# Layer 0's expert weights, a block at a time: from copies out of a resident table to one transfer from DRAM

## The chip, the cores and the metric

The kernel runs on one NeuronCore of a Trainium2 chip. Its engines work side by side, each through its own list of instructions, and wait for each other on semaphores: TensorE (PE, with its weight loads PEld), VectorE (DVE), ScalarE (ACT), GpSimd (POOL) and SyncE (SP), which here issues most DMA transfers and computes nothing. Sixteen DMA engines move the data. The metric is the device time of one execution in microseconds (us), the median of several runs; smaller is better.

## The reference, cut to what matters

Two layers, each with a gated cross-attention of 4,096 tokens (32 sequences of 128, width 128) to a context of 77 keys each and then a gated mixture of 8 experts, of which each token takes 2. The change touches the experts of layer 0:

```python
x_MD = x.reshape(M, Dd)
h_NM2H = jnp.einsum('md,ndh->nmh', x_MD, Wl1) + bl1[:, None, :]
a_NMH, b_NMH = (h_NM2H[..., :H], h_NM2H[..., H:])
y_NMD = jnp.einsum('nmh,nhd->nmd', jax.nn.silu(a_NMH) * b_NMH, Wl2) + bl2[:, None, :]
y_MD = jnp.einsum('mn,nmd->md', ew_MN, y_NMD)
```

`Wl1` is 8 experts of 128 x 512 numbers in float32, 256 KB each. `ew_MN` has two numbers that are not zero in each token's row, so only the two experts that a token chose have to be computed for it.

## The kernel before, in words

**Stages.** Attention 0 (32 sequences), the experts of layer 0, attention 1 (64 half sequences), the experts of layer 1. `order` (L364) writes one list of tasks, `plan`, by hand; every engine walks through it and does its own part of each task, in this order and no other. The tail of a stage is woven into the beginning of the next.

**Routing.** During attention 0 each token's row is scattered to `x_rows` in DRAM, where each expert has a region. Tables made on the chip say for each block of 128 rows where it begins (`row_of`) and which expert it has: `expert_of` holds the expert's number times 512, `bias_at` the number times 128. Layer 0 has 71 blocks (`BLOCKS[0]`), the first 33 known from five of the eight groups of tokens, the rest later.

**A block of layer 0** goes through these tasks, two steps or so apart (`expert_steps`, L302):

- `fetch`: SyncE reads the block's first row into a register (`row_register`, L806, its load is L807) and issues a transfer of 72 KB from `x_rows` into one of eleven places, `x_norm` or `x_far` (L869). It waits until the `up` matmuls of the block eleven before have read the place. Fetches run ten blocks ahead (`AHEAD`). Those of blocks 6 to 9 also wait for the last matmuls of attention 0 (`pv`), as their places lie over its buffers.
- `turn`: TensorE transposes the rows (L1174), ScalarE copies them out of PSUM as `xb` (L1379). ScalarE reads the expert into a register (L759) and copies half of its weights, 128 x 256, from the resident table `up0` into one of four places of `block_w` (L1386); VectorE does the same with the other half (L1783).
- `up`: TensorE multiplies: four matmuls, each in two passes of float32, hence 8 records (L1185). ScalarE makes `gate` of one half (L1396).
- `hide`: VectorE makes `hidden` of the other half and `gate` (L1791). Both PSUM banks of `up` are then free for the block after the next.
- `down`, `store`: TensorE multiplies with the second weights (L1205), VectorE adds the bias (`y_sb`, L1807), ScalarE issues the store to `y_list` (L1405).

The table `up0` is loaded in attention 0, one expert in each of eight steps (`expert`, 256 KB, by `load`, L780). The profile calls both `up0` and `block_w` by the name `up`, as it does layer 1's table `up1`.

**What else SyncE does in this stage**, in the plan's order between fetches: 8 `tail` transfers (L839), the load of layer 1's 8 experts (L780, 128 KB each), then for attention 1 two times four key stores (`k_rows`, L876) and twelve times two key loads (`k_load`, L896), and behind the last fetch the query store (L879) and three query loads (L901). Attention 1's first score matmul (L1007) needs these queries and the last block's `hidden`.

**In attention 0** SyncE stores values to `v_rows` and reads them back in another form (L845, L853, L854); the second table of matrices, `("tables", 1)`, goes through the same queue behind the eight `expert` loads.

**VectorE's other work in the stage**: the routing of the last tokens, the second table of blocks, then `places` (L1750 to L1758), eight times five small instructions, and `combine` (L1819).

```python
for _ in range(2):
    known = not tails and not any(t[0] in ("rank", "totals", "blocks") for t in late)
    if fetched <= s + AHEAD and fetched < (n_blocks if known else FIRST_BLOCKS[layer]):
        step.append(("fetch", first + fetched))
        fetched += 1
```

Of the kernel before, what the change touches and what calls it, by code (L numbers as in the profile page):

```python
# [25 lines left out]
P = 128  # L26
# [75 lines left out]

BR, WR, HR = 4, 4, 3

ON_PE = list(range(1, LAST, 2))
# [58 lines left out]
def attention0_steps(tasks):  # L164
    values = value_halves()
    background = [("ctx", i) for i in range(2, CTX_SETS)] + [("weights1",), ("tables", 0)]
    background += [("expert", 0, e) for e in range(NEXP)] + [("tables", 1)]
    for u in range(NSEQ + 4):
        step = []
        more = prepare_attention0_at(u) if u < NSEQ else ([], [], [], [])  # L170
        if u < NSEQ:
            step += [("score0", u)] + more[0] + [("exp0", u)]
        if 0 <= u - 2 < NSEQ:
            step.append(("weigh0", u - 2))
        if u < NSEQ:
            step += [("v0_load", u)] + values[u][:1] + [("divide0", u)] + more[1]
        if 0 <= u - 1 < NSEQ:
            step.append(("turn0", u - 1))
        if u < NSEQ:
            step += values[u][1:] + [("bias0", u)] + more[2]  # L180
        step += more[3] + tasks.get(u, [])
        if background:
            step.append(background.pop(0))
        if u == NSEQ - 1:
            step += [("fetch", i) for i in range(AHEAD)]
        yield step

# [114 lines left out]
def expert_steps(layer, tasks, begun, after):  # L302
# [20 lines left out]
    for s in range(max(max(combines) + 1, n_blocks + 4 + (layer == 0))):  # L323
        step = []
        if 0 <= s - 2 < n_blocks:
            step.append(("up", first + s - 2))
        for _ in range(2):
            known = not tails and not any(t[0] in ("rank", "totals", "blocks") for t in late)
            if fetched <= s + AHEAD and fetched < (n_blocks if known else FIRST_BLOCKS[layer]):
                step.append(("fetch", first + fetched))  # L330
                fetched += 1
# [64 lines left out]
def flamingo_two_layers(nc, a, out):  # L396
# [79 lines left out]
    with ExitStack() as stack:  # L476
# [53 lines left out]
        with nc.sbuf_tensor("attention_raw", [P, NEXP, TWOH0], F32) as attention_raw:  # L530
            raw = [attention_raw[:, i, :] for i in range(NEXP)]
        up0 = sbuf("up0", [P, NEXP, TWOH0])
        with nc.sbuf_tensor("ctx_raw", [P, CTX_BLOCKS, D], F32) as ctx_raw:
# [209 lines left out]
        def landed(slot, n, ring):  # L743

            return 16 * len(range(slot, max(n, 0), ring))

        def listed(slot, n):

# [27 lines left out]
        def _(sync):  # L776
# [26 lines left out]

            values_out = [0, 0]

            def row_register(entry, most):  # L806
                return nc.s_assert_within(sync.value_load(entry), 0, most, skip_runtime_bounds_check_because="the table is made of these")  # L807

            for t in plan:
# [15 lines left out]
                elif t[0] == "expert":  # L825
                    layer, e = t[1:]
                    if layer == 0:
                        w.wait_ge("split_mm", place["wvo", 1] + 1)
                        w.wait_ge("weights1", 6)
                        load(up0[:, e, :], a["L0_ffn_Wl1"][e], "up0")  # L830
                    else:
                        w.wait_ge("split_mm", place["k0", NG - 1, NH0 - 1] + 1)
                        w.wait_ge("v0_mm", 2 * CTX_BLOCKS)
                        load(up1[:, e, 0, :], a["L1_ffn_w1"][e], "up1")
                elif t[0] == "tail":
# [19 lines left out]
                elif t[0] == "fetch":  # L855
# [12 lines left out]
                    r = row_register(row_of[0:1, k, s:s + 1], SLOTS - P)  # L868
                    sync.dma_start(x_in(i), x_rows[layer][bass.ds(r, P), :]).then_inc(sem(f"x_in{i % XR}"), 16)  # L869
                elif t[0] == "rest" and t[1] in ("k1", "q1"):  # L870
                    g = t[2]
# [52 lines left out]
        def _(pe):  # L924
# [135 lines left out]
            for t in plan:  # L1060
# [107 lines left out]
                elif kind == "turn":  # L1168
                    i = t[1]
                    layer = layer_of(i)  # L1170
                    w.wait_ge(f"x_in{i % XR}", landed(i % XR, i + 1, XR))
                    w.wait_ge("prob_t", 2 * (NSEQ + layer * U1))
                    w.wait_ge("xb", i - 1)
                    pe.transpose(banks[:, X_BANK[i % 2], 0:P], x_in(i)[:, 0:D], ident[:, :]).then_inc(sem("x_turned"))  # L1174
                elif kind == "up":
                    i = t[1]
                    layer = layer_of(i)
                    w.wait_ge("block_w_act", min(i + 1, BLOCKS[0]))
                    w.wait_ge("block_w_dve", i + 1)
                    w.wait_ge("exp", 2 * NSEQ)  # L1180
# [3 lines left out]
                    for part in range(4 if layer == 0 else 2):  # L1184
                        done = pe.matmul(banks[:, UP_BANK[i % 2], part * P:(part + 1) * P], block_w[:, i % WR, part // 2, part % 2 * P:(part % 2 + 1) * P], xb[:, i % BR, :],  # L1185
                                         start=True, stop=True)
# [56 lines left out]
        def _(act):  # L1243
# [12 lines left out]
            for t in plan:  # L1256
# [117 lines left out]
                elif kind == "turn":  # L1374
# [4 lines left out]
                    act.activation(xb[:, i % BR, :], banks[:, X_BANK[i % 2], 0:P], ACT.Copy).then_inc(sem("xb"))  # L1379
                    if i < BLOCKS[0]:  # L1380
                        at = expert_register(act, w, i)
                        w.wait_ge("in_up0", 16 * NEXP)
                        w.wait_ge("split_mm", place["k0", NG - 1, NH0 - 1] + 1)
                        w.wait_ge("v0_mm", 2 * CTX_BLOCKS)
# [52 lines left out]
        def _(dve):  # L1437
# [14 lines left out]
            for t in plan:  # L1452
# [306 lines left out]
                elif kind == "block_bias":  # L1759
                    k = t[2]  # L1760
                    w.wait_ge("block_bias_mm", k + 1)
                    dve.tensor_copy(block_bias[:, k, :, 0:PART_BLOCKS[0][k]], banks[:, ROUTE_BANK, 0:4 * PART_BLOCKS[0][k]].rearrange("p (q s) -> p q s", q=4)).then_inc(sem("block_bias"))
                elif kind == "turn":
                    i = t[1]

                    _, k, s = of_block(i)
                    layer = layer_of(i)
                    if layer == 1:
                        w.wait_ge(f"y_out{i % YR}", stored(i % YR, i - YR))
                        w.wait_ge(f"x_in{i % XR}", landed(i % XR, i + 1, XR))  # L1770
                        at = i % (2 * YR)
                        dve.scalar_tensor_tensor(result_at[:, at:at + 1], x_in(i)[:, D + 1:D + 2], block_e[:, k, s:s + 1], x_in(i)[:, D:D + 1],
                                                 ALU.not_equal, ALU.add).then_inc(sem("result_at"))
                    at = expert_register(dve, w, i)
                    w.wait_ge(f"in_up{layer}", 16 * NEXP)
                    w.wait_ge("up", i - WR + 1)
                    if layer == 0:
                        w.wait_ge("split_mm", place["k0", NG - 1, NH0 - 1] + 1)
                        w.wait_ge("v0_mm", 2 * CTX_BLOCKS)
                        src = up0[:, :, :].rearrange("p e n -> p (e n)")[:, HID1:]  # L1780
                    else:
                        src = up1[:, :, :, :].rearrange("p e t n -> p (e t n)")
                    dve.tensor_copy(block_w[:, i % WR, 1 - layer, :], src[:, bass.ds(at, HID1)]).then_inc(sem("block_w_dve"))  # L1783
                elif kind == "hide":
# [230 lines left out]
```

## Time and profile before

| | us |
|---|---|
| median of 3 runs (743.65 to 746.05) | 743.86 |
| the profiled execution, its own time | 742.87 |
| its span, first to last instruction | 741.1 |

| engine | busy us | share of the span |
|---|---|---|
| TensorE matmul | 629.2 | 85% |
| VectorE | 554.7 | 75% |
| ScalarE | 443.7 | 60% |
| GpSimd | 442.7 | 60% |

The mean granted TensorE clock is 0.938 of full speed, and the DMA queue of SyncE moved 62.83 MB, that of ScalarE 8.41 and that of GpSimd 17.19. Busy time counts no register loads, no waits and no issuing of DMA, so SyncE has no line in this table. What its queue did is read from the timeline of its transfer instructions, marked SPq, and from the waits of that queue. Matmuls are pipelined: records overlap, and what counts is the distance between starts.

### The profile page before, as it was taken

The page shows a single profiled execution, that of the slowest core. Times are in us where ns is not written, and L with a number is a line of the kernel's source. Part 1 is how long each engine was busy: PE and PEld are TensorE (multiplying, and loading weights), DVE is VectorE, ACT ScalarE, POOL GpSimd, SP SyncE. Part 2 cuts the span into 40 slices and gives each one's busy share as a digit, 9 for nine tenths or more (in the row PEclk, how much of TensorE's full clock was granted, in tenths as well). Part 3 has the DMA queues.
Part 4 walks back from the last instruction along what each step waited for, and adds up shares of the span by engine and source line. Part 5 has one row for each costly group of instructions (what it writes and reads, how often), then busy time and mean ns, then how long its engine had stood idle before and what let it go on. Part 6 is the DMA issues. An engine that isn't in the chain of part 4 may idle for free.

```text
span 741.1 us, 16455 instructions
## 1 busy us (share of the span) xinstructions
PE 629.2 (85%) x4501; PEld 572.2 (77%) x4501; DVE 554.7 (75%) x1931; ACT 443.7 (60%) x1275; POOL 442.7 (60%) x658
## 2 busy tenths in 40 slices
PE   6889879888876889789878888889979898799996
PEld 4668769888865889779767777778868787779885
DVE  3368678888876688888788879878897786655783
ACT  2477567767753656567566676756756655344452
POOL 4034337778766743305658778876756667766651
PEclk9599989999997999999899999989999999899999
DMA  9445658444432345345424525424334102433455
GB/s 259 140 114 138 188 145 216 143 138 132 142 115 69 108 126 157 95 101 140 130 82 124 122 72 111 121 60 122 89 76 109 42 17 85 130 97 98 136 179 164
DMA packets 132774, 89.48 MB, mean 121 GB/s; under 512 B 31508, under 2 KB 121780, under 8 KB 132652
## 3 DMA queue, kind: packets, MB, share of 16 engines
q1 hardware_dynamic: 108540, 62.83, 32.3%
q0 software_dynamic: 7904, 17.19, 7.3%
q10 hardware_dynamic: 16240, 8.41, 4.1%
q8 instruction: 38, 0.62, 0.4%
q14 instruction: 52, 0.43, 0.2%
HBM read 50.73 MB, written 39.85 MB: 122 GB/s over the span
## 4 chain that ended last, share of the span: by engine, by line
PE 37%; DVE 25%; ACT 11%; issue 8%; POOL 8%; SPq 5%; DMA 4%; DVEq 2%; ACTq 0%; POOLq 0%
PE banks L1185 6%; PE banks L1048 5%; PE banks L1205 4%; POOL gathered L1979 3%; SPq L845 3%; DVE row_max L1445 2%; PE banks L1226 2%; PE banks L1015 2%; PE banks L928 2%; PE banks L1033 2%; ACT prob L1317 2%; DMA v_rows<-vo 2%; PE banks L1216 2%; PE banks L991 2%; PE banks L1107 1%
## 5 line engine op out<-in xcount | busy, mean ns | idle before, releaser
L1970 POOL DMA_INDIRECT x_rows<-xm,row x120 | 121.1, 1009 | 37.9 <-issue 28.9
L1185 PE MATMUL banks<-xb,up 128*128 128x128 f32 x820 | 120.3, 285 | 20.4 <-DVE hidden L1791 10.2
L1185 PEld LDWEIGHTS banks<-xb,up 128*128 128x128 f32 x820 | 106.5, 197 | 31.5 <-issue 12.3
L1979 POOL DMA_INDIRECT gathered<-y_list,row x64 | 62.8, 981 | 54.7 <-issue 51.4
L1048 PE MATMUL banks<-v_flat,prob_t 128*128 128x108 f32 (+2 forms) x640 | 86.2, 283 | 7.9 <-POOL v_flat L1932 6.4
L1048 PEld LDWEIGHTS banks<-v_flat,prob_t 128*128 128x128 f32 (+1 forms) x640 | 79.2, 196 | 16.2 <-issue 9.5
L1342 ACT ACTIVATE prob_t<-banks 128x512 f32<-128x512 f32 x192 | 73.4, 440 | 28.0 <-PE banks L1015 27.0
L1205 PE MATMUL banks<-down,hidden 128*128 x536 | 84.4, 282 | 2.2 <-DVE y_sb L1809 1.7
L1985 POOL DMA_INDIRECT y_rows<-y_sb,result_at x63 | 60.7, 964 | 29.2 <-issue 11.8
L1932 POOL TENSOR_TENSOR v_flat<-v_raw,row_head 104x64 f32<-104x64 f32 (+1 forms) x128 | 55.9, 464 | 32.6 <-ACT v_raw L1358 32.3
L1205 PEld LDWEIGHTS banks<-down,hidden 128*128 128x128 f32 x536 | 72.7, 197 | 3.0 <-issue 2.8
L1898 POOL TENSOR_TENSOR prob<-prob,inv_sum 128x616 f32<-128x616 f32 x32 | 39.1, 1222 | 54.7 <-DVE inv_sum L1508 54.5
L1396 ACT ACTIVATE gate<-banks,block_bias 128x128 f32<-128x128 f32 x142 | 44.2, 363 | 41.7 <-PE banks L1185 39.5
L1445 DVE TENSOR_REDUCE row_max<-banks 128x8 f32<-128x616 f32 x64 | 50.4, 788 | 11.8 <-PE banks L1007 11.8
L1015 PE MATMUL banks<-ident,prob 128*128 128x128 f32 (+1 forms) x375 | 57.6, 288 | 0.0
L1783 DVE COPY up<-up 128x256 f32 x134 | 43.1, 321 | 16.6 <-issue 9.2
L1033 PE MATMUL banks<-vo_flat,prob_t 128*128 128x128 f32 (+1 forms) x320 | 47.7, 303 | 4.0 <-issue 2.0
L1033 PEld LDWEIGHTS banks<-vo_flat,prob_t 128*128 128x128 f32 (+1 forms) x320 | 45.4, 218 | 5.2 <-ACT prob_t L1342 2.9
L1791 DVE SCALAR_TENSOR_TENSOR hidden<-banks,block_bias,gate 128x128 f32<-128x128 f32 x142 | 42.9, 343 | 8.3 <-ACT gate L1396 7.3
L1317 ACT ACTIVATE prob<-banks,row_max 128x77 f32<-128x77 f32 x128 | 30.8, 324 | 29.7 <-DVE row_max L1492 29.7
L1015 PEld LDWEIGHTS banks<-ident,prob 128*128 128x128 f32 (+1 forms) x375 | 47.2, 149 | 0.8
L1358 ACT ACTIVATE v_raw<-banks 128x512 f32<-128x512 f32 x64 | 28.0, 437 | 30.9 <-PE banks L1107 30.9
(251 smaller groups left out, 1666.2 us busy)
## 6 DMA issues: line engine op xcount, KB each, us to landing
vo_flat<-v_rows SPq DMA_DIRECT2D x32, 256.0 KB
x_norm<-x_rows SPq DMA_DIRECT2D x74, 72.0 KB
v_rows<-vo SPq DMA_DIRECT2D x38, 128.0 KB
y_list<-y_sb ACTq DMA_DIRECT2D x71, 64.0 KB
x_far<-x_rows SPq DMA_DIRECT2D x60, 72.0 KB
q_rows<-up_raw SPq DMA_DIRECT2D x8, 512.0 KB
q_even<-q_rows SPq DMA_DIRECT2D x12, 256.0 KB
q_odd<-q_rows SPq DMA_DIRECT2D x12, 256.0 KB
```

Of the source, the lines that this page charges most:

```text
L1015: done = pe.transpose(banks[0:chunk_rows[c], PT_BANK[k], c % 4 * SEQ:(c % 4 + 1) * SEQ], flat[:, c * P:c * P + chunk_rows[c]], ident[:, :])
L1033: done = pe.matmul(banks[:, O_BANK, 0:D], prob_t[0:rows, b % 2, c, :], vo_flat[0:rows, b % 2, c, :], start=c == 0, stop=c == CHUNKS - 1)
L1048: done = pe.matmul(banks[:, O_BANK, half * width:half * width + cols], prob_t[0:rows, u % 2, c, :], v1_flat[0:rows, first:first + cols], s ...
L1185: done = pe.matmul(banks[:, UP_BANK[i % 2], part * P:(part + 1) * P], block_w[:, i % WR, part // 2, part % 2 * P:(part % 2 + 1) * P], xb[: ...
L1205: done = pe.matmul(banks[:, Y_BANK[i % 2], 0:D], hidden[:, i % HR, half, :], of_expert(flat[:, (2 * layer + half) * D:], i, D), start=half ...
L1317: done = act.activation(prob[:, b % 2, h, :], banks[:, S_BANK[1], h % 4 * NKEY:(h % 4 + 1) * NKEY], ACT.Exp, bias=row_min[:, b % 2, h:h + ...
L1342: act.activation(dst, banks[0:rows, PT_BANK[k], 0:len(chunks) * SEQ], ACT.Copy).then_inc(sem("prob_t"))
L1445: dve.tensor_reduce(m_view, s_view, AX.X, ALU.max).then_inc(sem("row_max"))
L1932: pool.tensor_tensor(v1_rows[0:rows, b % 2, half, chunks[0]:chunks[-1] + 1, :, 0:DK1], v1_raw[0:rows, chunks[0]:chunks[-1] + 1, half, :, : ...
L1970: pool.indirect_dma_start(out=x_rows[layer][:, :], out_offset=bass.IndirectOffsetOnAxis(ap=row[:, n, c:c + 1], axis=0), in_=xm[:, i % 2, j ...
L1979: pool.indirect_dma_start(out=gathered[:, b % GR, n, :], out_offset=None, in_=y_list[0:blocks_of_tile(0, b) * P, :], in_offset=bass.Indire ...
L1985: pool.indirect_dma_start(out=y_rows[:, :], out_offset=bass.IndirectOffsetOnAxis(ap=result_at[:, i % (2 * YR):i % (2 * YR) + 1], axis=0), ...
```

## The change

For a block of layer 0 SyncE now gets a task `weights`. It reads `bias_at` into a register, which is also the first row of the expert's weights where `Wl1` is taken as 1,024 rows of 512, and issues one transfer of 256 KB from DRAM into one of eight places, `weights0`, which take the room of `up0`. The first eight stand in the plan behind the first ten fetches; later, step `s` has the one for block `s + 7`, ahead of its fetch for block `s + 10`. The task waits until the block's rows are there (`x_in`; both transfers count on one semaphore) and until the `up` matmuls of the block eight before are done. The `up` matmuls read `weights0` and wait for the transfer. ScalarE and VectorE copy nothing for layer 0 and read no register for it in `turn`. The eight loads of `up0` in attention 0 are gone, and `("tables", 1)` takes the place of the first of them. Layer 1 is as before.

```diff
--- before.py
+++ after.py
@@ -101,6 +101,7 @@
 BR, WR, HR = 4, 4, 3
+WR0 = 8
@@ -164,7 +165,7 @@
     background = [("ctx", i) for i in range(2, CTX_SETS)] + [("weights1",), ("tables", 0)]
-    background += [("expert", 0, e) for e in range(NEXP)] + [("tables", 1)]
+    background += [("tables", 1)]
@@ -183,6 +184,7 @@
         if u == NSEQ - 1:
             step += [("fetch", i) for i in range(AHEAD)]
+            step += [("weights", i) for i in range(WR0)]
@@ -324,6 +326,8 @@
             step.append(("up", first + s - 2))
+        if layer == 0:
+            step += [("weights", j) for j in (s + WR0 - 1,) if WR0 <= j < n_blocks]
         for _ in range(2):
@@ -529,7 +533,7 @@
-        up0 = sbuf("up0", [P, NEXP, TWOH0])
+        weights0 = sbuf("weights0", [P, WR0, TWOH0])
@@ -744,6 +748,10 @@
+        def rows_in(i):
+
+            return landed(i % XR, i + 1, XR) + landed(i % XR, min(i, BLOCKS[0]), XR)
+
@@ -802,6 +810,7 @@
+            weight_rows = a["L0_ffn_Wl1"].rearrange("e d n -> (e d) n")
@@ -824,14 +833,9 @@
                 elif t[0] == "expert":
                     layer, e = t[1:]
-                    if layer == 0:
-                        w.wait_ge("split_mm", place["wvo", 1] + 1)
-                        w.wait_ge("weights1", 6)
-                        load(up0[:, e, :], a["L0_ffn_Wl1"][e], "up0")
-                    else:
...
@@ -867,6 +871,16 @@
+                elif t[0] == "weights":
+                    i = t[1]
+                    _, k, s = of_block(i)
+                    w.wait_ge("bias_of", 2 * k + 1)
+                    w.wait_ge(f"x_in{i % XR}", rows_in(i))
+                    w.wait_ge("up", i - WR0 + 1)
+                    w.wait_ge("split_mm", place["wvo", 1] + 1)
+                    w.wait_ge("weights1", 6)
+                    r = row_register(bias_at[0:1, k, s:s + 1], (NEXP - 1) * D)
+                    sync.dma_start(weights0[:, i % WR0, :], weight_rows[bass.ds(r, D), :]).then_inc(sem(f"x_in{i % XR}"), 16)
@@ -1168,21 +1182,23 @@
-                    w.wait_ge(f"x_in{i % XR}", landed(i % XR, i + 1, XR))
+                    w.wait_ge(f"x_in{i % XR}", rows_in(i))
...
-                    w.wait_ge("block_w_act", min(i + 1, BLOCKS[0]))
-                    w.wait_ge("block_w_dve", i + 1)
+                    if layer == 0:
+                        w.wait_ge(f"x_in{i % XR}", rows_in(i) + 16)
+                    w.wait_ge("block_w_dve", i + 1 - BLOCKS[0])
...
-                        done = pe.matmul(banks[:, UP_BANK[i % 2], part * P:(part + 1) * P], block_w[:, i % WR, part // 2, part % 2 * P:(part % 2 + 1) * P], xb[:, i % BR, :],
+                        of_part = weights0[:, i % WR0, part * P:(part + 1) * P] if layer == 0 else block_w[:, i % WR, 0, part * P:(part + 1) * P]
+                        done = pe.matmul(banks[:, UP_BANK[i % 2], part * P:(part + 1) * P], of_part, xb[:, i % BR, :],
@@ -1377,14 +1393,6 @@
                     act.activation(xb[:, i % BR, :], banks[:, X_BANK[i % 2], 0:P], ACT.Copy).then_inc(sem("xb"))
-                    if i < BLOCKS[0]:
-                        at = expert_register(act, w, i)
...
-                        w.wait_ge("up", i - WR + 1)
-                        act.activation(block_w[:, i % WR, 0, :], up0[:, :, :].rearrange("p e n -> p (e n)")[:, bass.ds(at, HID1)],
-                                       ACT.Copy).then_inc(sem("block_w_act"))
@@ -1760,27 +1768,20 @@
-                elif kind == "turn":
+                elif kind == "turn" and t[1] >= BLOCKS[0]:
...
-                    if layer == 0:
-                        w.wait_ge("split_mm", place["k0", NG - 1, NH0 - 1] + 1)
-                        w.wait_ge("v0_mm", 2 * CTX_BLOCKS)
-                        src = up0[:, :, :].rearrange("p e n -> p (e n)")[:, HID1:]
...
-                    dve.tensor_copy(block_w[:, i % WR, 1 - layer, :], src[:, bass.ds(at, HID1)]).then_inc(sem("block_w_dve"))
+                    dve.tensor_copy(block_w[:, i % WR, 0, :], src[:, bass.ds(at, HID1)]).then_inc(sem("block_w_dve"))
```

## Rows read from the trace of the kernel before

**Rows 1.** Stretch 243 to 376 us: length, busy by engine, clock, DMA share, GB/s.

```profile
243.00:376.00 133.00, 116.32 (x952) 111.89 (x950) 106.79 (x419) 83.00 (x296) 56.78 (x67) 0.96 0.47 125
```

**Rows 2.** Groups by line, 240 to 375 us: busy us, mean ns, idle before.

```profile
L1185 PE MATMUL banks<-xb,up 128*128 128x128 f32 x567 | 79.4, 284 | 15.3 <-DVE hidden L1791 10.2 <-ACT up L1386 2.3 <-DVE up L1783 1.7
...
L1386 ACT ACTIVATE up<-up 128x256 f32 x70 | 29.7, 424 | 0.5 <-issue 0.5
...
L1783 DVE COPY up<-up 128x256 f32 x70 | 22.4, 320 | 13.5 <-issue 7.6 <-PE banks L1185 3.7
```

**Rows 3.** Timeline of TensorE: start us, length us, line, operation.

```profile
242.65 1.45 PE L1185 MATMUL banks<-xb,up 128*128 128x128 f32 x8
...
331.86 1.06 PE L1185 MATMUL banks<-xb,up 128*128 128x128 f32 x8
...
333.31 1.06 PE L1185 MATMUL banks<-xb,up 128*128 128x128 f32 x8
...
374.27 1.06 PE L1185 MATMUL banks<-xb,up 128*128 128x128 f32 x8
```

**Rows 4.** Waits in SyncE's queue, 242.5 to 358.1 us: total us, times, longest.

```profile
SPq L807 <- PE banks L1185: 24.2, 28, 2.6
SPq L876 <- DVE up_raw L1459: 1.4, 1, 1.4
```

**Rows 5.** Timeline of SyncE's queue, transfer instructions alone; runs of like ones merged.

```profile
239.38 3.56 SPq L869 DMA_DIRECT2D x_far<-x_rows  x5
...
268.40 1.63 SPq L839 DMA_DIRECT2D x_rows<-empty_rows  x2
...
282.99 0.42 SPq L780 DMA_DIRECT2D up<-in_L_ffn_w_dram  x1
...
283.96 0.33 SPq L869 DMA_DIRECT2D x_far<-x_rows  x1
...
337.83 1.15 SPq L869 DMA_DIRECT2D x_norm<-x_rows  x2
...
339.03 1.42 SPq L896 DMA_DIRECT2D k_odd<-k_rows  x2
...
341.50 1.15 SPq L869 DMA_DIRECT2D x_far<-x_rows  x2
...
356.95 1.15 SPq L869 DMA_DIRECT2D x_norm<-x_rows  x2
```

**Rows 6.** Timeline where the stage hands over to attention 1, SyncE, VectorE, TensorE.

```profile
364.98 0.39 SPq L879 DMA_DIRECT2D q_rows<-up_raw  x1
...
368.03 2.19 SPq L901 DMA_DIRECT2D q_even<-q_rows  x3
...
376.03 0.61 DVE L1791 SCALAR_TENSOR_TENSOR hidden<-banks,block_bias,gate 128x128 f32<-128x128 f32 x2
...
376.83 0.52 PE L1007 MATMUL banks<-k_even,q_even 96*128 96x308 f32 x2
```

**Rows 7.** Instructions of three lines: ns least/median/most, first and last start us.

```profile
L807 SPq TENSOR_LOAD <-row_of x134: 262/268/875, 228.6 to 705.2; - x134
...
L869 SPq DMA_DIRECT2D x_norm<-x_rows x74: 332/333/1328, 229.6 to 705.7; - x74
...
L780 SPq DMA_DIRECT2D up<-in_L_ffn_Wl_dram x8: 351/400/861, 77.6 to 117.2; - x8
...
L780 SPq DMA_DIRECT2D up<-in_L_ffn_w_dram x8: 424/426/431, 281.7 to 292.5; - x8
```

**Rows 8.** DMA issues by line: count, KB each, median us from issue to landing.

```profile
up<-in_L_ffn_Wl_dram SPq DMA_DIRECT2D x8, 256.0 KB, 2.8
...
up<-in_L_ffn_w_dram SPq DMA_DIRECT2D x8, 128.0 KB, 2.3
```

**Rows 9.** Timeline of SyncE's queue around the tables of layer 1.

```profile
122.67 1.18 SPq L780 DMA_DIRECT2D down<-in_L_ffn_w_dram  x2
...
125.24 1.51 SPq L853 DMA_DIRECT2D vo_flat<-v_rows  x1
```

More of the change, by code:

```diff
@@ L826, in _ @@
                     layer, e = t[1:]
-                    if layer == 0:
-                        w.wait_ge("split_mm", place["wvo", 1] + 1)
-                        w.wait_ge("weights1", 6)
-                        load(up0[:, e, :], a["L0_ffn_Wl1"][e], "up0")
-                    else:
-                        w.wait_ge("split_mm", place["k0", NG - 1, NH0 - 1] + 1)
-                        w.wait_ge("v0_mm", 2 * CTX_BLOCKS)
-                        load(up1[:, e, 0, :], a["L1_ffn_w1"][e], "up1")
+                    w.wait_ge("split_mm", place["k0", NG - 1, NH0 - 1] + 1)
+                    w.wait_ge("v0_mm", 2 * CTX_BLOCKS)
+                    load(up1[:, e, 0, :], a["L1_ffn_w1"][e], "up1")
                 elif t[0] == "tail":
@@ L1379, in _ @@
                     act.activation(xb[:, i % BR, :], banks[:, X_BANK[i % 2], 0:P], ACT.Copy).then_inc(sem("xb"))
-                    if i < BLOCKS[0]:
-                        at = expert_register(act, w, i)
-                        w.wait_ge("in_up0", 16 * NEXP)
-                        w.wait_ge("split_mm", place["k0", NG - 1, NH0 - 1] + 1)
-                        w.wait_ge("v0_mm", 2 * CTX_BLOCKS)
-                        w.wait_ge("up", i - WR + 1)
-                        act.activation(block_w[:, i % WR, 0, :], up0[:, :, :].rearrange("p e n -> p (e n)")[:, bass.ds(at, HID1)],
-                                       ACT.Copy).then_inc(sem("block_w_act"))
                 elif kind == "up":
@@ L1762, in _ @@
                     dve.tensor_copy(block_bias[:, k, :, 0:PART_BLOCKS[0][k]], banks[:, ROUTE_BANK, 0:4 * PART_BLOCKS[0][k]].rearrange("p (q s) -> p q s", q=4)).then_inc(sem("block_bias"))
-                elif kind == "turn":
+                elif kind == "turn" and t[1] >= BLOCKS[0]:
                     i = t[1]
                     _, k, s = of_block(i)
[L1767 to L1773, printed above, removed]
+                    w.wait_ge(f"y_out{i % YR}", stored(i % YR, i - YR))
+                    w.wait_ge(f"x_in{i % XR}", rows_in(i))
+                    at = i % (2 * YR)
+                    dve.scalar_tensor_tensor(result_at[:, at:at + 1], x_in(i)[:, D + 1:D + 2], block_e[:, k, s:s + 1], x_in(i)[:, D:D + 1],
+                                             ALU.not_equal, ALU.add).then_inc(sem("result_at"))
                     at = expert_register(dve, w, i)
-                    w.wait_ge(f"in_up{layer}", 16 * NEXP)
+                    w.wait_ge("in_up1", 16 * NEXP)
                     w.wait_ge("up", i - WR + 1)
-                    if layer == 0:
-                        w.wait_ge("split_mm", place["k0", NG - 1, NH0 - 1] + 1)
-                        w.wait_ge("v0_mm", 2 * CTX_BLOCKS)
-                        src = up0[:, :, :].rearrange("p e n -> p (e n)")[:, HID1:]
-                    else:
-                        src = up1[:, :, :, :].rearrange("p e t n -> p (e t n)")
-                    dve.tensor_copy(block_w[:, i % WR, 1 - layer, :], src[:, bass.ds(at, HID1)]).then_inc(sem("block_w_dve"))
+                    src = up1[:, :, :, :].rearrange("p e t n -> p (e t n)")
+                    dve.tensor_copy(block_w[:, i % WR, 0, :], src[:, bass.ds(at, HID1)]).then_inc(sem("block_w_dve"))
                 elif kind == "hide":
```

## The prediction

> **What bounds the kernel now.** I read four views of the trace, each for one question.
>
> First the table of stretches, to find the stage. The change touches Layer 0's expert blocks, which run from 243 to 376 us. In these 133 us TensorE is busy for 116.32 and VectorE for 106.79, ScalarE for 83.00, and the DMA engines' share is 0.47 [rows 1]. Nothing is quite full, so the next question is what TensorE waits for.
>
> Second, the groups by line in that stage. The up matmuls (L1185) waited 15.3 us in all, most for VectorE's `hidden` (10.2), some for the weight copies of ScalarE (2.3) and VectorE (1.7) [rows 2]. The two copies, which the change removes, took 29.7 and 22.4 us. An undisturbed block goes by in 1.45 us (331.86 to 333.31) [rows 3]; the 71 blocks ran from 242.65 to 374.27 us [rows 3], 1.88 us from one to the next. So TensorE binds most blocks and VectorE, late with small routing work plus its copy, makes the gaps. That is what the change has to gain: at most about 15 us.
>
> Third, the one that decides: SyncE's queue, which the engine table doesn't show as busy at all. From the end of fetch 9 (242.1: the five from 239.38 on end at 242.94, less one) to the end of fetch 70 (358.1) [rows 5] it waited 24.2 us for `up` and 1.4 us for `up_raw` [rows 4]. The span is 116.0 us, so 90.4 us went into issuing: 61 row fetches, 8 tails, 8 loads of layer 1's experts, 8 key stores and 24 key loads. It was 78% occupied. In the second half it was full: from 337.83 to 341.50 two fetches with two key loads take 3.67 us [rows 5], while TensorE needs 2.9 for two blocks. This did no harm, as fetches run ten blocks ahead.
>
> Fourth, the start of attention 1, where the stage hands over: the first score matmul stands at 376.83, just behind the last `hidden` (376.03) [rows 6]. SyncE's query store and loads (364.98 to 370.22) lie well before it.
>
> **The change part by part.**
>
> *71 weight issues on SyncE.* Each is a register load and a transfer, as a row fetch is. Five fetches that wait for nothing take 3.56 us with the last one 0.33 long [rows 5], so one costs 0.81. Of this the register load is 0.268 and the transfer instruction 0.333 [rows 7]; the rest, 0.21, lies between them. The transfer instruction of 256 KB of weights took 0.400 in the median, that of 128 KB 0.426 [rows 7]; I take 0.42, which makes 0.90 for an issue. Bounds: 0.60 with nothing between (0.268 + 0.333), and 1.13 as for a tail, whose pair takes 1.63 us with the second instruction 0.50 long [rows 5]. The nearest row is the fetch, the same code with another tensor. SyncE's spare time is 25.6 us, or 0.36 us for each of the 71. Even the lower bound is beyond that, so the spare is used up and the rest comes on top:
> 90.4 + 71 x 0.90 = 154.3 us; 242.1 + 154.3 = 396.4 us for the end of the last weight issue.
>
> The waits of the new step add nothing themselves. The row it asks for was fetched three steps earlier (over 5 us at the new pace), `up` is seven blocks back, and the rest is long past. SyncE is always the late one. Queued behind each weight issue are the next fetch, the tails and the key and query work, hence the next row.
>
> *From there to attention 1.* Before, q0's store began at 364.98 and its last load was issued at 370.22: 5.24 us, of which 2.6 is the wait for the store to land [rows 6]. The query store is planned behind the last weights, so the loads are issued by 396.4 + 5.2 = 401.6. Loads of 128 KB land in 2.3 us, of 256 KB in 2.8 [rows 8]; with 2.3 the queries are there at 403.9. The other path is shorter: the last weights land 2.8 us after their issue begins (396.0), at 398.8, and from the start of the last up matmul to the last `hidden` it took 374.27 to 376.64 [rows 3, 6], so 401.2. The first score goes from 376.83 to 403.9: **+27.1 us**.
>
> *The start.* Weights 0 stand behind fetch 9, which waits for the last attention row. They are issued at about 242.6 and land 2.8 later, 245.4, against 242.65 for the first up matmul now: 2.8 us late. This is on the path only where SyncE isn't, so it counts in the rivals, not in the sum.
>
> *The copies.* ScalarE's 29.7 and VectorE's 22.4 us go, with their register loads. The gaps of 15.3 us at L1185 would close, but they close under SyncE's pace (about 1.7 us a block, 2.7 with key loads). Worth 0 here, and at most 15.3.
>
> *Attention 0.* The eight loads of `up0` (77.6 to 117 us) go and the tables of layer 1 move from 122.67 [rows 9] to where the first of these loads stood, 77.6 [rows 7]. An `up0` load's issue (0.400) lies where the queue would otherwise wait for `v_rows` to land, so it costs nothing; if that cover goes, eight cost 3.2 us. Its 256 KB may delay the reads behind it. The tables hold the queue from 122.67 to 125.24, and the load behind them needs 1.51 us [rows 9], 4.1 us together; at the new place the landing covers a part. I take **-2 us**; ends -5 (loads and tables both gain) and +2 (other work covered the old place and nothing does the new).
>
> *DMA engines.* 256 KB landed in 2.8 us and 128 KB in 2.3 [rows 8], so 128 KB more cost 0.5 and one block's weights about 1.0 us of all engines. The share of 0.47 over 133 us is 62 us now [rows 1]; 71 more make 133. The new stage lasts some 155, so the engines are nearly full but not the bound. The first 30 us, with scattered rows besides, may cost SyncE 0 to 3 us: none in the sum, 3 in the range.
>
> Here a rule speaks otherwise. The Trainium skill ("DMA: Bandwidth & Descriptors", Issuing engines are not separate DMA queues) says that the sequencer's time to start a DMA is usually small beside the DMA itself. By it the transfers would be the price and the sum would be that of the second rival below; here the trace disagrees: from [rows 5, 7, 8] an issue (0.90) is about as long as the moving (1.0).
>
> **Sum.** +27.1 - 2 = +25 us: 742.87 + 25 = 767.9 for the profiled execution. The median of three runs stood 1.0 us above that execution, so **769 us**.
>
> **The rivals.**
>
> *Faster: the queue keeps up.* If an issue costs SyncE less than 0.36 us (register load and transfer overlapping with what follows), the weights are always there, the gaps of 15.3 us close, and the late start costs 2.8: 743.9 - 15.3 + 2.8 - 2 = 729 us. For it: VectorE's waits, and the eight places, which give 11 us of lead. Against it: the 3.67 us of [rows 5], where the queue is full already; the transfer instruction by itself takes 0.33 at least, and the register load stands in order before it. Chance 0.08.
>
> *About the same: the transfers bind, not the issue.* If issuing overlaps but 133 us of transfers must fit, the stage lasts as long as now (133 us) with a start 2.8 us later: 743.9 + 2.8 = 747 us, between 741 and 752. For it: the share of [rows 1]. Against it: [rows 5] again. Chance 0.08.
>
> *Much slower: register loads wait behind large transfers.* One register load in SyncE's queue took 0.875 us instead of 0.268 [rows 7], and between the key loads' end and the next fetch 1.05 us pass (340.45 to 341.50) [rows 5] instead of 0.48. If each weight transfer did this to the next load, 71 x 0.6 = 43 us come on top: 812 us. Against it: after the 128 KB loads the next fetch follows 0.55 us behind (283.41 to 283.96) [rows 5]. Chance 0.08.
>
> By the Trainium skill's floor for such a load, about 600 ns ("DMA: Bandwidth & Descriptors", Latency and other measured facts), 71 x 0.33 = 24 us would come on top of my sum; the row's median of 0.268 disagrees.
>
> That the change doesn't do what it says can be left out: the removed copies are in plain sight in the code.
>
> **How the numbers follow.** The forecast has 0.76. Its low end is 0.60 an issue (-21) and -5 in attention 0 (-3), 745; its high end 1.13 an issue (+16) and 3 for the engines, 788. The range leaves out the rivals of 729 and 812 and takes the middle of the second: 745 to 788. About 0.3% or 2.2 us is what a measurement of this kernel can tell from no change. Slower: 0.76 + 0.08 + half of the second rival, 0.88. Same: 0.04. Faster: 0.08.
>
> **What would show it.** Right: SyncE's queue in the stage waits almost nowhere for `up` (24.2 us now); the issues of weights and fetches follow each other at 1.7 us a pair, 5.4 us for two pairs with key loads; the up matmuls wait for the weight transfers and not for VectorE; the busy time of the copies at L1386 is gone and that of L1783 halved; the first score matmul comes at about 402. Wrong: waits for `up` of 20 us or more in SyncE's queue (the first rival); a DMA share above 0.9 through the stage with SyncE waiting for rows to land (the second); register loads of 0.8 us in the median (the third). My sum falls if an issue of weights costs under 0.5 us.

## The result and the profile after

The changed kernel takes 779.52 us (median of 10 runs, 777.13 to 785.47), the kernel before 743.58 us beside it: a ratio of 1.0503, 95% interval 1.0468 to 1.0537. It is slower by 36 us, where 25 were forecast. The profiled execution took 783.53 us, 40.7 above that of before; the sums below are made between these two.

First SyncE's queue, over the stretch from the end of fetch 9 (245.9 us) to the end of the last weights. The waits of it, all of them (total us, times, longest):

```profile
SPq L816 <- DMA x_norm<-x_rows: 1.4, 1, 1.4
```

Before there were 24.2 us of waits for `up` there [rows 4]; now there is none. But for these 1.4 us the queue issues without a pause for 160 us. Its timeline (start us, length us) shows the pace in the second half, and the end of the stage:

```profile
243.17 2.74 SPq L873 DMA_DIRECT2D x_far<-x_rows  x4
...
338.18 0.34 SPq L883 DMA_DIRECT2D weights<-in_L_ffn_Wl_dram  x1
338.99 0.33 SPq L873 DMA_DIRECT2D x_norm<-x_rows  x1
339.87 0.33 SPq L883 DMA_DIRECT2D weights<-in_L_ffn_Wl_dram  x1
340.68 0.33 SPq L873 DMA_DIRECT2D x_norm<-x_rows  x1
341.06 1.42 SPq L910 DMA_DIRECT2D k_even<-k_rows  x2
343.48 0.34 SPq L883 DMA_DIRECT2D weights<-in_L_ffn_Wl_dram  x1
...
402.64 3.72 SPq L883 DMA_DIRECT2D weights<-in_L_ffn_Wl_dram  x3
406.41 0.43 SPq L893 DMA_DIRECT2D q_rows<-up_raw  x1
411.05 1.35 SPq L915 DMA_DIRECT2D q_even<-q_rows  x3
```

Where nothing disturbs it, a pair of issues takes 1.69 us from one weight transfer to the next (338.18 to 339.87); two pairs with two key loads (338.18 to 343.48) take 5.30. TensorE could do a block in 1.45 [rows 3]. What it now waits for stands in its group (240 to 415 us), and the price in the timeline where attention 1 begins:

```profile
L1201 PE MATMUL banks<-xb,weights 128*128 128x128 f32 x568 | 88.5, 305 | 32.7 <-DMA weights<-in_L_ffn_Wl_dram 30.2 <-issue 1.2 <-DVE hidden L1792 0.5
```

```profile
416.80 0.88 PE L1021 MATMUL banks<-k_even,q_even 96*128 96x308 f32 x2 [4.66 <-DMA q_even<-q_rows]
```

The waits for `hidden` have shrunk from 10.2 to 0.5 us [rows 2], and 30.2 us of waits for weights stand in their place. The first score comes at 416.80, not 376.83 [rows 6]. The stretch of [rows 1] reads now:

```profile
243.00:376.00 133.00, 103.57 (x777) 97.83 (x776) 72.60 (x302) 50.11 (x183) 43.01 (x55) 0.92 0.74 209
```

The DMA engines' share went from 0.47 to 0.74, and every engine does less. Of this row alone one could think that the transfers have become the bound; the first experiment is about that.

**Where 40.7 us came from.** Fetch 9 is issued by 245.91 instead of 242.1 us: 3.8 us. From there to the first score it takes 170.9 us instead of 134.7: 36.2. From the first score to the end 365.0 instead of 364.3: 0.7.

### The profile page after: what moved, and what is told of

Same layout as the page of the kernel before. It is cut to its first block, busy times and chain, and to the rows that moved or that the text cites. A ratio compares the mean times of both kernels' runs of the same rounds, so it can differ in the third digit from the quotient of the medians.

```text
span 781.8 us, 16299 instructions
## 1 busy us (share of the span) xinstructions
PE 650.0 (83%) x4501; PEld 588.4 (75%) x4501; DVE 535.8 (69%) x1860; ACT 421.9 (54%) x1204; POOL 441.3 (56%) x658
## 4 chain that ended last, share of the span: by engine, by line
PE 33%; DVE 20%; SPq 19%; ACT 11%; issue 9%; POOL 4%; DMA 3%; ACTq 0%; DVEq 0%; POOLq 0%
SPq L816 6%; PE banks L1062 5%; SPq L883 4%; SPq L873 3%; PE banks L1201 3%; PE banks L1221 3%; PE banks L1029 2%; ACT prob L1333 2%; SPq L910 2%; DVE row_max L1453 2%; PE banks L1047 2%; PE banks L942 2%; PE banks L1242 2%; SPq L788 2%; PE banks L1232 2%
## 5 line engine op out<-in xcount | busy, mean ns | idle before, releaser
L1201 PE MATMUL banks<-xb,weights 128*128 128x128 f32 x568 | 88.5, 305 | 32.7 <-DMA weights<-in_L_ffn_Wl_dram 30.2
L1201 PEld LDWEIGHTS banks<-xb,weights 128*128 128x128 f32 x568 | 77.7, 212 | 39.7 <-DMA weights<-in_L_ffn_Wl_dram 36.6
L1221 PE MATMUL banks<-down,hidden 128*128 x536 | 87.4, 289 | 0.2
L1221 PEld LDWEIGHTS banks<-down,hidden 128*128 128x128 f32 x536 | 76.2, 205 | 0.6 <-issue 0.6
L1201 PE MATMUL banks<-xb,up 128*128 128x128 f32 x252 | 41.9, 292 | 7.5 <-DVE up L1784 6.7
L1201 PEld LDWEIGHTS banks<-xb,up 128*128 128x128 f32 x252 | 36.5, 204 | 15.0 <-DVE up L1784 9.9
L1469 DVE TENSOR_TENSOR k_t<-banks,k_t 128x308 fp32r<-128x308 f32 x64 | 29.6, 463 | 26.2 <-ACT k_t L1294 26.1
```

The lines of the kernel that those rows point to most:

```text
L1221: done = pe.matmul(banks[:, Y_BANK[i % 2], 0:D], hidden[:, i % HR, half, :], of_expert(flat[:, (2 * layer + half) * D:], i, D), start=half ...
```

## The experiments

The theory: the number of issues in SyncE's queue, at their price, sets the stage. The first rival: the moving of 71 x 256 KB does. The kernel before ran beside each; its median lay between 741.4 and 742.3 us in the three sets.

**1. Half the bytes, as many issues** (half_bytes).

```
-  sync.dma_start(weights0[:, i % WR0, :], weight_rows[bass.ds(r, D), :])...
+  sync.dma_start(weights0[:, i % WR0, 0:HID1], weight_rows[bass.ds(r, D), 0:HID1])...
-  of_part = weights0[:, i % WR0, part * P:(part + 1) * P] if layer == 0 else ...
+  of_part = weights0[:, i % WR0, part % 2 * P:(part % 2 + 1) * P] if layer == 0 else ...
```

> Only the first 256 of a block's 512 weight columns are brought in, and the up matmuls use them twice, so the second half of the first expert matrix is left out; the number of issues stays 71. Theory (SyncE's time per issue sets the pace): the pace stays at about 1.7 us a block, and only what the full DMA engines added goes, about 6 us of slower issues and 3 us of the query chain: 766 to 776 us, DMA share below 0.6. Rival (the moving of 256 KB sets the pace): half of 71 x 1.0 us goes, about 35 us: 744 us.

Measured: 778.3 us, ratio 1.0479 (1.0419 to 1.0538), which can't be told from the full width. The stretch of [rows 1] in this run, and the end of its queue:

```profile
243.00:376.00 133.00, 103.06 (x781) 97.90 (x782) 72.77 (x301) 50.08 (x183) 43.71 (x55) 0.93 0.57 154
```

```profile
242.19 2.75 SPq L873 DMA_DIRECT2D x_far<-x_rows  x4
...
401.18 2.08 SPq L883 DMA_DIRECT2D weights<-in_L_ffn_Wl_dram  x3
403.31 0.43 SPq L893 DMA_DIRECT2D q_rows<-up_raw  x1
407.13 1.29 SPq L915 DMA_DIRECT2D q_even<-q_rows  x3
```

The share of the DMA engines fell from 0.74 to 0.57 and the time did not follow. The queue still issues for 158.3 us (244.94 to 403.26). The rival falls. My own side of the expectation (766 to 776 us) was a little too hopeful: from fetch 9 to the last weights only some 2 us went with the bytes, 1.4 of them the wait for rows, and in the query chain 0.8 us (q store to q loads 3.8 instead of 4.6 us).

**2. No register load** (no_register).

```
-  r = row_register(bias_at[0:1, k, s:s + 1], (NEXP - 1) * D)
-  sync.dma_start(weights0[:, i % WR0, :], weight_rows[bass.ds(r, D), :])...
+  sync.dma_start(weights0[:, i % WR0, :], weight_rows[0:D, :])...
```

> Every block takes expert 0's weights, from a fixed address, so the choice of the expert's first matrix is left out; the 71 transfers of 256 KB stay and only the register load ahead of each goes. Theory (issue-bound): a register load and its gap are 0.27 to 0.48 us of SyncE, times 71 is 19 to 34 us: 746 to 760 us, a weight issue then 0.4 to 0.6 us. Rival (transfers bind): no change, 777 to 782 us.

Measured: 758.6 us, ratio 1.0195 (1.011 to 1.028). The same bytes, the same number of transfers, 21 us less. Its timeline in the second half, and the queue's waits from 243.6 to 383 us:

```profile
327.00 0.39 SPq L882 DMA_DIRECT2D weights<-in_L_ffn_Wl_dram  x1
328.09 0.34 SPq L873 DMA_DIRECT2D x_norm<-x_rows  x1
328.53 0.38 SPq L882 DMA_DIRECT2D weights<-in_L_ffn_Wl_dram  x1
329.38 0.34 SPq L873 DMA_DIRECT2D x_norm<-x_rows  x1
329.77 1.42 SPq L909 DMA_DIRECT2D k_even<-k_rows  x2
331.29 0.42 SPq L882 DMA_DIRECT2D weights<-in_L_ffn_Wl_dram  x1
```

```profile
SPq L500 <- PE banks L1200: 6.0, 11, 1.1
SPq L882 <- DMA x_norm<-x_rows: 3.1, 3, 1.6
SPq L882 <- DMA x_far<-x_rows: 1.3, 1, 1.3
```

Two pairs with key loads take 4.29 us (327.00 to 331.29) instead of 5.30: 0.5 us for each register load. Over the stage SyncE issued for 139.3 us (243.62 to 382.96) less 10.4 of waits, 128.9, against 160.45 - 1.4 = 159.05 with the loads: 30.1 / 71 = 0.42 us. So a register load with what hangs on it costs the queue some 0.4 to 0.5 us, though the instruction itself is 0.272 long in the median. Part of the rest are two short instructions at the transfer's line (`FUSED_REGOPS` and `MOVE`, 37 and 29 ns in the median at L883 of the changed kernel), which are gone with the load; what is left is time between instructions. Against that the transfer instruction, now with a fixed address, became longer (0.379 instead of 0.333 in the median). Of the 30 us gained 9 were lost again to waits (10.4 instead of 1.4), which a queue that is no longer late meets.

**3. The weights in ScalarE's queue** (weights_on_act), and **every third of them** (third_on_act). ON_ACT is true for all, or for i % 3 == 2; the issue stands behind ScalarE's `turn`, five blocks ahead.

```
+  elif kind == "weights" and ON_ACT(t[1]):       # in ScalarE's program
+      ...
+      act.dma_start(weights0[:, i % WR0, :], ...[bass.ds(r, D), :])...
```

> All 71 weight issues stand in ScalarE's queue, five blocks ahead, instead of SyncE's. Theory: SyncE's queue has its spare time back (waits of over 15 us for up), the first score comes at 368 to 385 us, and the time falls to 729 to 752 us, with TensorE, ScalarE's queue or the DMA engines as the next bound. Rival (transfers bind at after's pace): 777 to 782 us, whichever queue issues them. A second rival, ScalarE's queue as narrow as SyncE's (each issue holds back gate): over 760 us.

> Every third weight issue (23 of 71) stands in ScalarE's queue, the other 48 in SyncE's. Theory (each issue in SyncE's queue costs 0.88 us): 23 x 0.88 = 20 us less: 757 to 762 us, SyncE's queue still full. Rival (transfers bind): 777 to 782 us.

Measured: 752.53 us (1.0112, 1.0045 to 1.0179) for all, 770.55 us (1.0356, 1.0288 to 1.0423) for a third. With all on ScalarE, SyncE's longest waits from 243 to 373 us and TensorE's from 243 to 386 us are:

```profile
SPq L824 <- PE banks L1209: 25.4, 22, 5.9
SPq L508 <- DMA k_rows<-up_raw: 4.1, 2, 2.1
```

```profile
PE banks L1209 <- DVE hidden L1810: 10.9, 7, 4.1
PE banks L1209 <- issue: 6.5, 11, 1.2
```

The 25 us of waiting for `up` are back, the profile names no wait of TensorE for weights, and 27 us of the 36 are gone with the same transfers on the same DMA engines. The rule of the Trainium skill ("DMA: Bandwidth & Descriptors", Issuing engines are not separate DMA queues) that issuing from another engine saves only the sequencer's time to start the DMA agrees with this: the DMA engines stay the same. That this time is usually small beside the DMA itself does not hold in this queue, where an issue takes 0.88 us. The moving of 256 KB takes some 0.8 us of all engines, as I estimate from the two stretches above: the share fell by 0.17 of 133 us when 58 transfers there were halved, 0.39 us for each half.

The third on ScalarE gave 9 us where 17 to 22 were expected, and that is a miss of mine. SyncE's issuing did shrink by the right amount: 244.85 to 390.98 us less 8.5 us of waits is 137.6, which is 21.4 less, or 0.93 for each of 23. But 8.5 us of waits stood in its place, 4.2 of them for rows to land; the two largest:

```profile
SPq L824 <- DMA x_norm<-x_rows: 4.2, 3, 1.9
SPq L508 <- PE banks L1209: 3.1, 4, 1.1
```

The first score came 13.9 us earlier than in the changed kernel (402.9), but from there to the end it took 367.9 us instead of 365.0; why, no run here shows.

**4. Two thirds on ScalarE** (two_thirds_on_act; the same edit with i % 3 != 2).

> Two of three weight issues (47) in ScalarE's queue, every third (24) in SyncE's. Theory (SyncE's queue has room for about 25 us more and ScalarE's y stores were what held its gate back): SyncE's queue just full, 90 + 24 x 0.88 = 111 of about 116 us, and the time at or below that with all on ScalarE: 738 to 752 us. Rival (the third in SyncE's queue falls behind in the second half, where the key loads stand): 753 to 766 us, up matmuls waiting for the weights.

Measured: 762.29 us (1.0249, 1.0207 to 1.0292), slower than with all on ScalarE. My expectation fell, and the rival's too in its reason: the up matmuls waited not for weights but 20.2 us for `hidden`. Of the waits from 243 to 400 us, one of TensorE and two of ScalarE show where:

```profile
PE banks L1209 <- DVE hidden L1810: 20.2, 13, 2.9
ACT gate L1412 <- PE banks L1209: 36.1, 36, 2.5
ACT gate L1412 <- issue: 26.2, 7, 4.6
```

Seven times `gate` stood still for up to 4.6 us with nothing that the profile names; with all on ScalarE this group is 4.0 us, once. The timeline of ScalarE shows what came just before, here for the fourth of them:

```profile
330.46 0.28 ACT L1403 ACTIVATE xb<-banks 128x128 f32<-128x128 f32 x1
333.87 0.35 ACTq L1427 DMA_DIRECT2D weights<-in_L_ffn_Wl_dram  x1
...
334.81 0.63 ACT L1412 ACTIVATE gate<-banks,block_bias 128x128 f32<-128x128 f32 x2 [4.08 <-issue]
```

In all seven ScalarE does nothing between `xb` and a weight issue, and `gate` comes behind that issue. What the issue waits for is argued: by the program it waits for its block's rows, which SyncE fetches behind its own weight issues, so two queues that each hold part of a block's transfers can hold each other.

**5. All on ScalarE, half the bytes** (on_act_half_bytes; the edits of 1 and 3 together).

> All weight issues in ScalarE's queue and only the first 256 columns brought in and used twice (the second half of the first expert matrix is left out). With the queue no longer the bound, the transfers (DMA share up to 0.92 there) may be: if they are, the time falls by 5 us or more below that of 256 KB from ScalarE's queue, to 735 to 747 us; if the engines and the order in ScalarE's queue are, it stays at 749 to 754 us.

Measured: 744.9 us, ratio 1.0046 (1.0022 to 1.007), 7.6 us below 256 KB from the same queue. The two ran in different sets and the intervals of their ratios overlap (1.0045 to 1.0179 there), but nine of the ten times here lie below all four of the other. So the bytes very likely cost something once SyncE's queue is out of the way, though with it full no cost could be told from the scatter (experiment 1). TensorE's waits for `hidden` are 6.7 us here, with no copy left on VectorE or ScalarE.

**6. The key work in ScalarE's queue, the weights on SyncE** (keys_on_act).

```
-  elif t[0] == "rest" and t[1] in ("k1", "q1"):
+  elif t[0] == "rest" and t[1] in ("k1", "q1") and (t[1] == "q1" or t[2] > 1):
-  elif t[0] in ("k_load", "q_load"):
+  elif t[0] == "q_load" or t[0] == "k_load" and t[1] > 1:
...
+  elif kind == "k_load" and t[1] < 2:            # in ScalarE's program, as k1's stores
+      act.dma_start(k_diag[g % 2][...], src[i])...
```

> The changed kernel, its weights in SyncE's queue, with the 8 key stores and 24 key loads of attention 1's first two groups issued by ScalarE instead. Theory (whatever leaves SyncE's queue shortens the stage): two key loads cost 5.3 - 2 x 1.69 = 1.9 us of SyncE, 24 loads 23 us and 8 stores about 5: 28 us less, or less if TensorE's pace of about 1.45 to 1.6 us a block comes first: 750 to 760 us, the first score at 388 to 398. Rival (only the weights' own issue or their bytes count): 775 to 780 us.

Measured: 757.4 us, ratio 1.0198 (1.0172 to 1.0224); the first score at 391.5. The weights stayed where the change put them, and 22 us went. From fetch 9's end (243.87) SyncE's queue comes to its last weights at 379.33:

```profile
241.12 2.75 SPq L873 DMA_DIRECT2D x_far<-x_rows  x4
...
376.64 2.69 SPq L883 DMA_DIRECT2D weights<-in_L_ffn_Wl_dram  x3
380.43 0.39 SPq L893 DMA_DIRECT2D q_rows<-up_raw  x1
```

That is 135.5 us with 4.5 of waits, 131.0 of issuing: 28.1 less than 159.05, and 28 had been worked out. So it is the sum of what the queue issues that sets the stage: taking other issues out of it helps as taking weights out does.

**7. The tables of layer 1** (tables_late: the changed kernel with the tables at their old place; tables_first: the kernel before with only the tables moved; on_act_tables_late: weights on ScalarE and the tables at their old place).

```
 tables_late   -  background += [("tables", 1)]
               +  background += [("nothing",)] * NEXP + [("tables", 1)]
 tables_first  -  background += [("expert", 0, e) for e in range(NEXP)] + [("tables", 1)]
               +  background += [("tables", 1)] + [("expert", 0, e) for e in range(NEXP)]
```

> The changed kernel with layer 1's tables loaded where they stood before, eight background places later. Forecast of the prediction (the early place gains up to 5 us or loses up to 2; the sum took -2 for it and the removed loads together): if the early place is what costs attention 0 its 2 to 4 us in the profiles after the change, fetch 9 ends at 241.5 to 243 and the time falls to 775 to 777 us; if the place is worth nothing, fetch 9 ends at 243.5 to 246 and the time is 778 to 781 us.

> The kernel before with layer 1's tables ahead of the eight loads of layer 0's expert weights instead of behind them; nothing else. If the early place costs: fetch 9 ends 2 to 4 us later than 242.1 and the time is 2 to 4 us above the kernel before. If it gains (the prediction's choice): 2 us below. If attention 0 is bound by its engines and the clock: within 1.5 us of the kernel before.

> All weight issues in ScalarE's queue and layer 1's tables loaded at their old place. If the two effects add: 752.5 less 4 to 5 us, 747 to 749 us, fetch 9 ends near 240 us; still above the kernel before by what the transfers of 256 KB cost beside the rows (about 7 us with the half-width run). It beats the kernel before only if the gaps of its up matmuls close: below 740 us.

Measured: tables_late 775.27 us (1.0432, 1.0404 to 1.046), tables_first 744.22 us (1.0027, 1.0002 to 1.0051), on_act_tables_late 749.42 us (1.0093, 1.0068 to 1.0118). The early place costs: 0.2 to 3.8 us in the kernel before, and about 4 us in the changed one (779.52 to 775.27, with intervals of the ratios that don't overlap). In the last pair the intervals overlap and show no difference. The stretch from 80 to 90 us, of the changed kernel, of tables_first and of tables_late, one below the other:

```profile
80.00:90.00 10.00, 6.50 (x28) 5.99 (x29) 3.47 (x8) 5.15 (x16) 1.63 (x2) 0.71 0.76 186
```

```profile
80.00:90.00 10.00, 6.20 (x29) 5.72 (x28) 3.29 (x9) 4.51 (x15) 1.64 (x2) 0.67 0.81 196
```

```profile
80.00:90.00 10.00, 9.28 (x65) 8.56 (x64) 6.31 (x21) 7.38 (x21) 3.74 (x6) 0.95 0.37 105
```

With the tables at their early place TensorE has half as many matmuls in these 10 us (28 and 29 instead of 65), and its granted clock is 0.71 and 0.67 instead of 0.95, a mean between its two levels of 1.2 and 2.4 GHz; it was busy for 6.5 and 6.2 of the 10 us instead of 9.28. tables_late came to this stretch 2.4 us early and makes the contrast too large: the kernel before has 55 matmuls and 0.86 there. The timeline tells why, here for the changed kernel and then for tables_late:

```profile
74.47 0.38 SPq L857 DMA_DIRECT2D vo_flat<-v_rows  x1
...
78.24 1.02 SPq L788 DMA_DIRECT2D down<-in_L_ffn_w_dram  x2
79.31 1.51 SPq L788 DMA_DIRECT2D router<-in_L_ffn_router_w_dram  x1
...
83.34 3.94 SPq L849 DMA_DIRECT2D v_rows<-vo  x8
86.66 0.60 ACT L1343 ACTIVATE vo<-banks 128x512 f32<-128x512 f32 x1 [4.85 <-DMA v_rows<-vo]
...
88.28 2.50 PE L1047 MATMUL banks<-vo_flat,prob_t 128*128 128x128 f32 x10 [3.16 <-ACT prob_t L1358]
...
89.59 0.38 SPq L857 DMA_DIRECT2D vo_flat<-v_rows  x1
```

```profile
72.03 0.38 SPq L857 DMA_DIRECT2D vo_flat<-v_rows  x1
...
78.04 3.94 SPq L849 DMA_DIRECT2D v_rows<-vo  x8
81.31 0.60 ACT L1343 ACTIVATE vo<-banks 128x512 f32<-128x512 f32 x1 [2.03 <-DMA v_rows<-vo]
...
82.93 1.38 PE L1047 MATMUL banks<-vo_flat,prob_t 128*128 128x128 f32 x10 [0.49 <-ACT prob_t L1358]
84.11 0.38 SPq L857 DMA_DIRECT2D vo_flat<-v_rows  x1
```

ScalarE fills `vo` with new values once SyncE has stored the old ones (`v_rows<-vo`). Behind the tables these stores start late, and ScalarE waits 4.85 us for them instead of 2.03. `prob_t`, the transposed probabilities, comes behind `vo` in ScalarE's order and is late with it, and TensorE waits 3.16 us instead of 0.49. From one load of values to the second behind it (74.47 to 89.59, 72.03 to 84.11) it takes 15.1 us instead of 12.1, so the tables cost some 3 us here; the kernel before and on_act_tables_late, which have the old place too, take 11.9 and 11.8.

At the old place, around 123 us, the tables held the queue as long [rows 9], but from 116 to 140 us ScalarE does not wait for these stores in the kernel before and in tables_late, and once, for 1.8 us, in on_act_tables_late. Fetch 9 ends at 239.88 us in tables_late, 242.1 before, 244.3 in tables_first, 241.97 in on_act_tables_late, and between 243.3 and 245.9 in the eight profiles of the changed kernel and of experiments 1 to 6, which have the early place.

**8. One more register load a block**, in the kernel before and in the changed one.

```
+  row_register(expert_of[0:1, k, s:s + 1], ...)   # one_more_load_before, ahead of a fetch
+  row_register(bias_at[0:1, k, s:s + 1], ...)     # one_more_load_after, ahead of a weight issue
```

> The kernel before with one more register load on SyncE ahead of each of the 71 fetches of layer 0's rows; its value is not used. At the price that the run without register loads showed (two pairs with key loads 4.3 instead of 5.3 us, so 0.44 to 0.5 each): 61 of them in the stage, 27 to 30 us against 25.6 us of waits. If the spare time of SyncE's queue can all be used: 742 to 747 us. If it lies in the first half and the second half, with the key loads, is full already: 750 to 757 us.

> The changed kernel with each weight issue's register load made twice. Theory (SyncE's queue is full, each load costs 0.44 to 0.5 us there): 71 x 0.44 to 0.5 = 31 to 35 us more, 808 to 815 us. Rival (the load's time overlaps with the transfer instruction, or transfers bind): below 790 us.

Measured: 742.37 us (1.0005, 0.9985 to 1.0026) and 780.55 us (1.0517, 1.0497 to 1.0537). These decide nothing, as the added load, whose value nobody uses, is not in the program that ran. The trace of the second has 71 loads of `bias_at` (ns least/median/most, first and last start us), as the changed kernel has:

```profile
L816 SPq TENSOR_LOAD <-bias_at x71: 262/273/959, 244.4 to 404.3; - x71
```

So they are repetitions of the two kernels, and good for that: the ratio of 1.0503 came again as 1.0517.

## Why the prediction was right in its main step, and where the others were off

*SyncE's queue sets the stage.* Right. The signs named ahead are there: no wait for `up`, 1.69 us a pair (1.7 had been said), 5.30 for two pairs with key loads (5.4), up matmuls waiting for weights. One is not: the first score comes at 416.80, not at about 402. Experiments 1, 2, 3 and 6 show the cause from four sides: fewer bytes change nothing that can be measured, shorter issues give 21 us, moving these issues away gives 27, moving other issues away gives 22.

*71 issues at 0.90.* Too small by 0.07. Clean pairs cost what was said (1.69 less a fetch's 0.81 is 0.88), but not all pairs are clean: the 34 that have nothing but a weight issue and a fetch in them take from 1.68 to 2.35 us, 1.82 in the mean. Over the whole stage it was (159.05 - 90.4) / 71 = 0.97 us, 4.8 us more, and 1.4 us of waiting for rows, at the very last weights, came on top, which the prediction had called nothing. With half the bytes the price is still (158.3 - 90.4) / 71 = 0.96, so full DMA engines are not the reason; what lengthens the other pairs is not settled.

*The query chain, 7.5 us.* Mis-sized: from the last weights (406.36) to the first score it is 10.4. The wait for the store is longer (store to loads 4.64 us instead of 3.05 [rows 6]), and the loads take 4.4 us from the end of their issue (412.40) to the score, where 2.3 was taken from the row of 128 KB. The query loads are of 256 KB each, so that was the wrong row of [rows 8], and no row there stands for three loads together.

With the 27.1 that were forecast these make the stage: 27.1 + 4.8 + 1.4 + 2.9 = 36.2 us, as measured.

*Attention 0, -2 us.* The wrong sign, and the step that failed as a thought: it costed the tables by how long they hold the queue, the same at both places, and not by who waits behind them. They were moved to a stretch where ScalarE waits for the stores that stand behind them in the queue, and TensorE for ScalarE. The ends were -5 and +2; the two profiles of the changed program say +2 to +4 (fetch 9 at 245.9, and at 244.3 in one_more_load_after, instead of 242.1). What the removed loads are worth by themselves stays open: fetch 9 ends at 239.88 in tables_late and at 241.97 in on_act_tables_late, which are the same up to there, against 242.1.

*The copies worth nothing here, at most 15.3.* The first half is right, as TensorE waits for weights. The second was too kind: with the queue out of the way and no copies, TensorE still waits 10.9 us for `hidden`, or 6.7 with half the bytes (it was 10.2 before). Either VectorE's copy was not what made `hidden` late, or ScalarE's issues ahead of `gate` took its place; no run here separates these. With all on ScalarE 1.96 us of the 10.9 stand right behind the 4.0 us in which `gate` stood still (experiment 4).

*DMA engines, 133 of some 155 us.* Too much: a share of 0.86 was reckoned and 0.74 measured. The estimate above has 0.8 us for 256 KB where 1.0 was taken.

*The sum.* All misses of its terms go the same way. The profiled execution took 15.6 us more than the 767.9 forecast for it; it stood 4.0 above the median of its kernel, where the one before stood 1.0 below, so the medians differ by 10.5 (769 and 779.52). That this lies within the range is owed to its high end, which had been set by dearer issues (1.13 us each); the longer query chain, the wait for rows and the cost in attention 0 were not in it, so in part it is luck.

*The rivals.* "The queue keeps up" (729) needed those gaps to close; even with SyncE's queue free they did not, and the run nearest to it, all on ScalarE with half the bytes, is 744.9. "The transfers bind" (747) is refused for this queue by experiment 1, yet may be close to what binds behind it: 752.5 against 744.9 with half the bytes (experiment 5). "Register loads wait behind large transfers" (812) did not happen: their median is 0.272 us and their longest 0.8. The Trainium skill's floor of about 600 ns for such a load ("DMA: Bandwidth & Descriptors", Latency and other measured facts) is above both the instruction's 0.27 and the 0.42 that taking it out gave back here.

No version here beats the kernel before: the best that transfers the full weights block by block is 749.42 us (1.0093).

## What to carry to other kernels

An engine that only issues transfers shows no busy time, but it has a budget: add up its issues over the stage, compare with its waits, and price an added issue by the distance from one start to the next, register load and gaps included. Halving the bytes with the number of transfers kept is the quick way to tell an issue-bound queue from bound DMA engines. When something is moved within a queue, what counts is who stands behind it at the new place; its own length says nothing of that.

## What the runs showed of the hardware that was not expected

A register load that is 0.27 us long cost its queue, with the two short instructions that go with it, 0.42 to 0.5 us. A DMA share of 0.74 over 133 us was no bound that could be measured (0.57 gave 778.3 us instead of 779.5). And on ScalarE's queue a 64 KB store's instruction, 0.33 us in the changed kernel, took 0.44 in the median and up to 1.44 us with the weights in the same queue (0.44 and 1.26 with half their bytes):

```profile
L1431 ACTq DMA_DIRECT2D y_list<-y_sb x71: 326/444/1436, 257.2 to 392.9; - x71
```
